# A fused recurrent and mixture-of-experts layer on eight cores: routed rows transposed by the DMA queue of SyncE instead of by TensorE

## What was changed

Tile i's transpose is now a DMA of SyncE, `dma_start_transpose` from `xs` (SBUF) to `xsT` (SBUF), in the new function `turn`. The PE transposes of these tiles, their PSUM bank and the ScalarE copy are gone. `xsT` has three buffers instead of two, and `xs` four instead of five. `turn(i + 3)` is issued once the matmuls of tile i are done, and it stands ahead of the store of tile i in SyncE's order. The gather of tile i waits for the transpose of tile i - 4 as well as for its `z`. The three loads of experts 6, 5 and 7 from `escr` are issued by ScalarE, after its last tanh, instead of by SyncE.

```diff
@@ -65,7 +65,6 @@
         B_T[_n + 1].append(("w", _w))
 B_T[1].append(("gate", 0))
 B_T[4].append(("rank", 0))
-B_T[30].append(("s", 0))
 
 
 EV = []
@@ -73,7 +72,6 @@
     EV += A_T[_u]
 for _n in range(32):
     EV += B_T[_n]
-EV += [("s", i) for i in range(1, NT)]
 EV += [("rms", b) for b in range(4)]
 EVN = {key: e for e, key in enumerate(EV)}
 
@@ -190,7 +188,8 @@
         nb = at("nb", [128, NX], F32, 128 * KB + 128 * 13)
         da = [at(f"da{i}", [128, 32], F32, 130 * KB + 128 * i) for i in range(6)]
 
-        xsT = [at(f"xsT{i}", [128, NCH, 128], BF16, (164 + 2 * i) * KB) for i in range(2)]
+        xsT_off = [164, 166, 176]
+        xsT = [at(f"xsT{i}", [128, NCH, 128], BF16, xsT_off[i] * KB) for i in range(3)]
         z = [at(f"z{i}", [128, D], F32, (168 + 4 * i) * KB) for i in range(2)]
 
         woT = at("woT", [128, NCH, D], BF16, 180 * KB)
@@ -200,8 +199,8 @@
         hb_off = [196, 198, 178]
         hb = [at(f"hb{i}", [128, D], BF16, hb_off[i] * KB) for i in range(3)]
         q = [at(f"q{i}", [128, D], BF16, (200 + 2 * i) * KB) for i in range(2)]
-        xs_off = [200, 202, 160, 162, 176]
-        xs = [at(f"xs{i}", [128, D], BF16, xs_off[i] * KB) for i in range(5)]
+        xs_off = [200, 202, 160, 162]
+        xs = [at(f"xs{i}", [128, D], BF16, xs_off[i] * KB) for i in range(4)]
         cur = [204 * KB]
 
         def tail(name, shape, dt):
@@ -279,7 +278,8 @@
             sem(s) for s in ("gate_dve", "oh_done", "rank_dve", "slot_done", "te_done"))
         ex_cast = [sem(f"ex_cast{e}") for e in range(5, 8)]
         ex_in = [sem(f"ex_in{e}") for e in range(8)]
-        xs_in = [sem(f"xs_in{i}") for i in range(5)]
+        xs_in = [sem(f"xs_in{i}") for i in range(4)]
+        xsT_in = [sem(f"xsT_in{i}") for i in range(3)]
         e_mm, z_done, h_done = sem("e_mm"), sem("z_done"), sem("h_done")
         hs_out = [sem(f"hs_out{i}") for i in range(3)]
         xres_in = [sem(f"xres_in{i}") for i in range(16)]
@@ -382,18 +382,24 @@
             sync.dma_start(smap[:], map_h[:, 0:1].rearrange("(p i) o -> p (i o)", p=128)).then_inc(map_in, 16)
             for n in range(23, NW):
                 load_w(n)
+            def turn(i):
+                if i >= 3:
+                    sync.wait_ge(e_mm, 2 * (i - 2))
+                sync.wait_ge(xs_in[i % 4], 16 * (i // 4 + 1))
+                sync.dma_start_transpose(xsT[i % 3][:], xs[i % 4][:]).then_inc(xsT_in[i % 3], 16)
+
+            sync.wait_ge(r_mm, 24)
+            turn(0)
+            turn(1)
             sync.wait_ge(r_mm, 32)
-            for e in (6, 5, 7):
-                if e == 5:
-                    sync.wait_ge(y_done, 32)
-                sync.wait_ge(ex_cast[e - 5], 16 * 8)
-                sync.dma_start(arena8[:, e * 16384:(e + 1) * 16384].bitcast(BF16), escr_h[e - 5]).then_inc(ex_in[e], 16)
-
+            turn(2)
             def load_res(t):
                 sync.wait_ge(e_mm, 2 * (16 + t // 4))
                 sync.dma_start(xres[t][:], xmain_h[t * 128:(t + 1) * 128, :]).then_inc(xres_in[t], 16)
 
             for i in range(NT):
+                if i + 3 < NT:
+                    turn(i + 3)
                 sync.wait_ge(h_done, i + 1)
                 sync.dma_start(hs_h[i * 128:(i + 1) * 128, :], hb[i % 3][:]).then_inc(hs_out[i % 3], 16)
                 if i >= 16:
@@ -435,11 +441,12 @@
                                      ewt_h[e, kc * 128:(kc + 1) * 128, :]).then_inc(ex_cast[e - 5], 16)
 
             def gather_xs(i):
-                if i >= 5:
-                    gpsimd.wait_ge(z_done, i - 4)
+                if i >= 4:
+                    gpsimd.wait_ge(z_done, i - 3)
+                    gpsimd.wait_ge(xsT_in[(i - 4) % 3], 16 * ((i - 4) // 3 + 1))
                 gpsimd.indirect_dma_start(
-                    out=xs[i % 5][:], out_offset=None, in_=xn_h[:, :],
-                    in_offset=bass.IndirectOffsetOnAxis(ap=smap[:, i:i + 1], axis=0)).then_inc(xs_in[i % 5], 16)
+                    out=xs[i % 4][:], out_offset=None, in_=xn_h[:, :],
+                    in_offset=bass.IndirectOffsetOnAxis(ap=smap[:, i:i + 1], axis=0)).then_inc(xs_in[i % 4], 16)
 
             for t in range(4, NX):
                 if NORM[t] == "P":
@@ -709,10 +716,10 @@
 
             for i in range(NT):
                 vector.wait_ge(e_mm, 2 * i + 2)
-                vector.wait_ge(xs_in[i % 5], 16 * (i // 5 + 1))
+                vector.wait_ge(xs_in[i % 4], 16 * (i // 4 + 1))
                 if i >= 2:
                     vector.wait_ge(h_done, i - 1)
-                vector.tensor_tensor(z[i % 2][:], pair(i), xs[i % 5][:], ALU.add).then_inc(z_done, 1)
+                vector.tensor_tensor(z[i % 2][:], pair(i), xs[i % 4][:], ALU.add).then_inc(z_done, 1)
             for t in range(16):
                 vector.wait_ge(wo_mm, t + 1)
                 vector.wait_ge(rms_out, t // 4 + 1)
@@ -776,10 +783,8 @@
                 src = tbank16(key).rearrange("p (k o) -> p k o", k=NCH)
                 if kind == "x":
                     dst = xg[i // 4][:, :, (i % 4) * 128:(i % 4 + 1) * 128]
-                elif kind == "w":
+                else:
                     dst = wkvr[WSEQ[i]][:]
-                else:
-                    dst = xsT[i % 2][:]
                 scalar.copy(dst, src).then_inc(free_sem(key), 1)
 
             rstds(0)
@@ -810,9 +815,7 @@
             for n in range(32):
                 c, g = BU[n]
                 for key in B_T[n]:
-                    if key[0] == "s" or (key[0] == "w" and WSEQ[key[1]][0] == "r"):
-                        if key[0] == "s":
-                            scalar.wait_ge(r_mm, 24)
+                    if key[0] == "w" and WSEQ[key[1]][0] == "r":
                         evict(key)
                 for w in B_ABS[n]:
                     row_abs(w)
@@ -829,16 +832,18 @@
                 if n == 27:
                     scalar.preload_act_table_set("silu_and_others")
 
+            for e in (6, 5, 7):
+                if e == 5:
+                    scalar.wait_ge(y_done, 32)
+                scalar.wait_ge(ex_cast[e - 5], 16 * 8)
+                scalar.dma_start(arena8[:, e * 16384:(e + 1) * 16384].bitcast(BF16), escr_h[e - 5]).then_inc(ex_in[e], 16)
+
             def square(t):
                 if t >= 4:
                     full(scalar, ("rms", t // 4 - 1))
                 scalar.activation(sq[t % 4][:], yall[:, :, t * 128:(t + 1) * 128], AF.Square).then_inc(sq_done, 1)
 
             for i in range(NT):
-                if i + 1 < NT:
-                    if i >= 1:
-                        scalar.wait_ge(e_mm, 2 * i)
-                    evict(("s", i + 1))
                 scalar.wait_ge(z_done, i + 1)
                 if i >= 3:
                     scalar.wait_ge(hs_out[i % 3], 16 * (i // 3))
@@ -885,16 +890,13 @@
                 if kind == "x":
                     normed(tensor, i)
                     src = xnt[i % 8]
-                elif kind == "w":
+                else:
                     m, c = WSEQ[i]
                     if m == "o":
                         tensor.wait_ge(w_osc, c + 1)
                     else:
                         tensor.wait_ge(w_tern, i + 1)
                     src = q[i % 2]
-                else:
-                    tensor.wait_ge(xs_in[i % 5], 16 * (i // 5 + 1))
-                    src = xs[i % 5]
                 claim(key)
                 tb = tbank16(key)
                 for kc in range(NCH):
@@ -968,8 +970,6 @@
 
             ereg = tensor.alloc_register("expert_rows")
             for i in range(NT):
-                if i + 1 < NT:
-                    transposes(("s", i + 1))
                 if i == 0:
                     tensor.wait_ge(te_done, 1)
                 tensor.reg_load(ereg, tei[0:1, i:i + 1])
@@ -985,11 +985,11 @@
                     tensor.wait_ge(th_done, 32)
                 else:
                     tensor.wait_ge(z_done, i - 2)
-                await_freed([("s", i)])
+                tensor.wait_ge(xsT_in[i % 3], 16 * (i // 3 + 1))
                 for nh in range(2):
                     for kc in range(NCH):
                         rows = arena8[:, bass.ds(off + (kc * D + nh * 512) * 2, 1024)].bitcast(BF16)
-                        inst = tensor.matmul(bank(PAIR[i % 3][nh]), xsT[i % 2][:, kc, :], rows,
+                        inst = tensor.matmul(bank(PAIR[i % 3][nh]), xsT[i % 3][:, kc, :], rows,
                                              start=(kc == 0), stop=(kc == NCH - 1))
                         tensor.free_register(bass.RegisterHandle(inst.ins.ins[0].regref, ereg.engine))
                     inst.then_inc(e_mm, 1)
```

## What the kernel has to compute

```python
xn = _layernorm(x, axis=-1)                        # x: (4, 4096, 1024) float32
# recurrent branch: r, k, v by ternary-weight projections, a decayed
# cumulative sum of k*v, rmsnorm, and the projection by Wo
s = _L0_attn_ref(xn, Wr, Wk, Wv, Wo, decay, ln_w)
# expert branch: each row goes to one of 8 experts
scores = jnp.einsum('bsh,eh->bse', xn, gate_w)
chosen = jnp.argmax(scores, axis=-1)
onehot = jax.nn.one_hot(chosen, 8)
expert_out = jnp.einsum('bsh,efh->bsef', xn, expert_w)
g = _silu(xn + jnp.einsum('bsef,bse->bsf', expert_out, onehot))
out = x + s * g
```

## The kernel as it stood

| | before |
|---|---|
| time, median of 3 runs | 577.98 us (577.58 to 580.75) |
| profiled execution, its own time | 580.31 us |
| span of that execution (slowest of 8 cores) | 578.8 us (564.8 to 578.8) |
| PE, DVE, ACT, POOL busy | 84%, 62%, 39%, 25% |
| PE transposes of `xs`, first and last start | 403.8 and 501.3 us |
| DMA, mean over the span | 164 GB/s |

### Profiler output for the unedited kernel

The page is one execution under the profiler, slowest core; times in us unless marked ns, Lnnn a source line. Parts: engine busy times, 40 slices in busy tenths (PEclk is TensorE's granted clock), DMA queues, the critical chain, the costliest instruction groups (busy, mean ns, idle before and its releaser), DMA issues.

```text
span 578.8 us, 9383 instructions; the slowest of 8 cores (564.8 to 578.8 us)
## 1 busy us (share of the span) xinstructions
PE 485.3 (84%) x2873; PEld 239.8 (41%) x2873; DVE 357.5 (62%) x528; ACT 228.1 (39%) x305; POOL 142.1 (25%) x153
## 2 busy tenths in 40 slices
PE   0386966888999999888298888999958999989995
PEld 0233533444455554333144444444423555434442
DVE  5684888666388648784588888676211323316586
ACT  3764552526568613231333331122404455472200
POOL 0033073094000440389100004100201222023350
PEclk9996998899999989989599999999978999989999
DMA  7966336237963699605999916500992446978985
GB/s 231 324 242 178 109 108 200 96 109 158 256 207 123 154 176 158 82 3 79 237 133 141 153 24 95 124 1 1 260 318 94 146 129 120 234 243 253 333 312 216
DMA packets 33775, 94.93 MB, mean 164 GB/s; under 512 B 5120, under 2 KB 5248, under 8 KB 33344
## 3 DMA queue, kind: packets, MB, share of 16 engines
q1 hardware_dynamic: 20880, 67.33, 35.4%
q0 software_dynamic: 12848, 27.02, 29.2%
HBM read 92.47 MB, written 24.92 MB: 203 GB/s over the span
## 4 chain that ended last, share of the span: by engine, by line
PE 49%; DMA 14%; DVE 12%; issue 11%; POOL 8%; ACT 4%; SPq 1%; DVEq 1%; ACTq 0%; POOLq 0%
PE ps L906 24%; PE ps L992 12%; PE ps L1022 8%; POOL xnt L424 4%; DMA hsrows<-hb 4%; PE ps L901 4%; DMA wst<-wv 4%; POOL slotmap L460 3%; DVE kg L602 2%; DMA wst<-wo 2%; DVE tneg L532 2%; DMA xst<-xmain 2%; DMA hg<-hsrows,slot 2%; DVE kg L596 1%; DVE kg L591 1%
## 5 line engine op out<-in xcount | busy, mean ns | idle before, releaser
L906 PE MATMUL ps<-xg,wk 128*128 128x512 bf16 x512 | 131.4, 403 | 7.4 <-ACT xg L783 3.6
L906 PE MATMUL ps<-xg,wv 128*128 128x512 bf16 x512 | 123.2, 384 | 0.0
L992 PE MATMUL ps<-arena,xsT 128*128 x368 | 87.2, 392 | 5.0 <-ACT xsT L783 4.6
L906 PEld LDWEIGHTS ps<-xg,wv 128*128 128x128 bf16 x512 | 51.0, 100 | 63.9 <-issue 6.2
L906 PEld LDWEIGHTS ps<-xg,wk 128*128 128x128 bf16 x512 | 50.3, 102 | 64.1 <-issue 18.8
L715 DVE TENSOR_TENSOR z<-ps,xs 128x1024 f32<-128x1024 f32 x23 | 28.2, 1225 | 76.6 <-PE ps L992 76.6
L825 ACT ACTIVATE th<-ps,hwr 128x512 f32<-128x512 f32 x32 | 21.9, 683 | 106.8 <-PE ps L906 106.8
L906 PE MATMUL ps<-xg,wr 128*128 128x512 bf16 x256 | 60.5, 379 | 0.0
L1022 PE MATMUL ps<-woT,yall 128*128 128x512 bf16 x256 | 57.7, 387 | 0.9 <-DVE ot L722 0.9
L992 PEld LDWEIGHTS ps<-arena,xsT 128*128 128x128 bf16 x368 | 36.3, 100 | 46.7 <-issue 11.2
L901 PE MATMUL ps<-cbs,xnt 128*128 128x128 bf16 x256 | 21.8, 239 | 38.6 <-DVE xnt L676 13.7
(11 more groups left out here) (109 smaller groups left out, 571.0 us busy)
## 6 DMA issues: line engine op xcount, KB each, us to landing
arena<-ewt POOLq DMA_DIRECT2D x40, 256.0 KB, 11.8
xst<-xpre SPq DMA_DIRECT2D x16, 512.0 KB, 9.6
xst<-xmain SPq DMA_DIRECT2D x16, 512.0 KB, 4.2
xres<-xmain SPq DMA_DIRECT2D x16, 512.0 KB, 10.6
out<-ot SPq DMA_DIRECT2D x16, 512.0 KB, 5.4
escr<-ewt POOLq DMA_DIRECT2D x24, 256.0 KB, 35.3
arena<-escr SPq DMA_DIRECT2D x3, 2048.0 KB, 19.9
hsrows<-hb SPq DMA_DIRECT2D x23, 256.0 KB, 2.7
```

The source lines that it names most:

```text
L906: inst = tensor.matmul(bank(b), wkvr[m, c][:, kc, :], xg[g][:, kc, :], start=(kc == 0), stop=(kc == NCH - 1))
L992: inst = tensor.matmul(bank(PAIR[i % 3][nh]), xsT[i % 2][:, kc, :], rows, start=(kc == 0), stop=(kc == NCH - 1))
```

## Expected

The prediction took the DMA transfers to become the limit of the steady expert stage, in place of TensorE. It summed 578 us before, +8 us steady and +2 us at the start to 588 us, range 566 to 620.

## Timing with the edit

The kernel now needs 1.9% more time.

| | before | after |
|---|---|---|
| time, median | 579.37 us (577.58 to 581.3, 4 runs) | 593.3 us (588.91 to 594.45, 4 runs) |
| ratio after to before | | 1.0187, 95% interval 1.0132 to 1.0241 |
| span of the profiled execution, slowest core | 578.8 us | 592.7 us |
| expert stage, mean of 8 cores | 103.3 us | 112.6 us |
| expert stage, slowest core | 104.3 us | 118.5 us |

It starts at about the same time in both (404.1 us before and 403.6 us after, on the slowest core); the whole loss lies in it. The slowest core decides: from the slowest core before to the slowest after, the stage grew by 14.2 us, in the mean of the cores by 9.4.

A forecast was written before the change was run, and what follows sets the result against it.

The forecast's parts named there:

- the direction: Whole kernel: the change makes it slower, chance 0.58, against 0.33 for faster and 0.09 for within half a per cent.
- The saving: Steady expert stage, TensorE: removed transposes (0.45 us a tile) give back about 10 us over 23 tiles if transfers stay hidden.
- The steady cost: Steady expert stage: transfers become the limit at 4.3 to 4.4 us a tile, about +8 us over some 18 tiles.
- The loop that the forecast named as a second check: Four xs buffers: matmuls, z, gather and transpose stay under 3.45 us a tile only for transposes below about 5.3 us.
- The start of the stage: Start of expert stage: 6 MB of loads compete with gathers and transposes, and the fifth gather starts later; together +2 us.

## Afterwards

### Why the direction was right, and which terms of the sum were not

The forecast was 588 us, slower, range 566 to 620; measured were 593.3 us, a ratio of 1.0187 (1.0132 to 1.0241).

- **The saving was right.** TensorE's transposes cost 0.45 us in each period of 3.90 us, so 23 tiles had 10.3 us to give. They are gone, and with six `xs` buffers instead of four the tiles did run at 3.45 us, from 435 to 473 us.
- **The steady cost had the wrong limit.** The forecast put the engine time of a transpose at 2.4 us, three times that of a store, so that the DMA engines would be the limit at 4.3 to 4.4 us a tile, +8 us. No run shows these 2.4 us. Alone on the engines (expert loads left out, 401 to 402.8 us) the packets of one transpose took 74.3% of 16 engines, 1.3 us. Under load it was more: from 448 to 496 us SyncE's queue had 58.7% of 16 engines; less 0.8 us for each of 12 stores that leaves 18.6 us for about 12.5 transposes, 1.5 us each. All transfers together took 3.4 us a tile (87% of 48 us), and with six `xs` buffers the pace fell to 3.45 us a tile. So the engines were busy but not the limit.
- **The loop that the forecast named as a second check was the limit**: `z` of a tile frees a buffer, the gather fills it, the transfer transposes it, the matmuls follow, over four buffers. It was expected to reach 3.90 us a tile at a transpose of 7.1 us. It measured 15.47 us for four tiles, 3.87 a tile, at transposes of 3.1 to 5.3 us, because the gathers landed in 4.7 to 6.2 us in the loop instead of the 3.7 put in, and some 0.7 us pass between `z` and the gather. With the waits near the end, TensorE waited 10.6 us for `xsT` outside the first wait (mean of 8 cores). The saving of 10.3 us was thus used up: about 0 here, not +8.
- **The start of the stage was put at +2 us and holds the main part of the loss.** There TensorE waited 16.7 us for the transpose of tile 2 (mean of 8 cores, 15.1 to 19.3), against 10.7 us of waits in the whole stage before and 6.8 with the loads moved alone. The forecast named the competition of 6 MB with gathers and transposes, but priced it far too low.

Two terms were off in opposite directions: the steady part has about 8 us too much, and the start, put at +2 us, holds most of the 13.9 us measured. That the sum of 588 us came within 6 us of the time is therefore in part luck; what held is the saving, the loop and the direction.

**The main cause**: the transposes of the first tiles are issued together with the 6 MB of expert loads and do not get through. The first, issued in 1.23 us, landed after 25.9 us, and the second held SyncE for 19.46 us; with the loads left out each was issued in 1.22 us, and TensorE waited for neither. With the loads left out of both kernels the transfers cost 7 us (ratios 0.9871 and 0.9744); with the loads on ScalarE in both they cost 15.5 us (1.0187 and 0.9921). So about 8 us of the loss exist only with the loads. The intervals of the four ratios leave 1 to 15 us for this difference, but the stage itself, in the mean of 8 cores, says the same more sharply: the transfers lengthen it by 14.6 us with the loads and by 4.2 without. The other 7 us are the waits of the loop and of the transposes beside the loads of `xres` near the end, which ate the saving; how these 7 us divide was not measured in full. Six `xs` buffers took about 7 us off (1.0187 to 1.0066).

Why so small a transfer waits so long: it is short of turns more than of bytes. A transpose needs about 1,050 packets of 256 bytes, the three loads together have 432 packets of 14.6 KB in the mean. From 409 to 424 us the queue of the transposes and that of the loads sent 280 packets each, 0.07 MB and 4.06 MB. One packet for one packet, the transpose of tile 2 can't end before the loads have, and it landed at 429.82 us. The Trainium skill, "DMA: Bandwidth & Descriptors", section "Rules for kernel authors", says that transfers issued from two engines go through packet-interleaved rings on the same DMA engines. The trace agrees, with the 280 packets of each. With 2 KB packets in the loads and the same bytes the transpose of tile 2 was through 5.7 us after its issue and the second was issued in 1.22 us. But that second one still took until 425 us beside some 1,000 packets of the loads, and the time of the kernel hardly changed (590.71 us, ratio 1.0156, 1.0102 to 1.0211). So the size of the packets explains the first wait; that smaller ones repair the loss is not shown.

The move of the loads by itself was no part of the loss. Alone it gained 0.8% (0.9921, 0.9879 to 0.9963). The 1.9% is this gain and the 2.7% of the transposes together. Whether the transposes would have cost less with the loads left on SyncE's queue was not run.

The clock adds a little. While TensorE waited for tile 2 on the slowest core the granted clock fell to 0.50 (418 to 430 us), the lower level of 1.2 GHz, and the tile after the wait took 6.52 us for its 16 matmuls, later ones 3.63. Before, the tile after a shorter wait took 5.30 us, so this is worth about 1 us against the kernel before. The slowest core counts as well: the stage grew by 9.4 us in the mean but by 13.6 from the longest core before to the longest after, as the cores now lie further apart (107.7 to 118.5 us, before 100.0 to 104.9).

### What to carry to other kernels

Before work is moved from a compute engine to a DMA queue, follow the loop that its buffer closes, with durations under load: here 0.45 us of TensorE time became 3 to 5 us of latency in a four-buffer loop, and the period stayed where it was. Look also at what else is in flight when the transfer is issued: a transfer of many small packets crawls beside one of large packets, even if it has a small part of the bytes and the large ones come from another engine's queue; here the two queues sent 280 packets each in 15 us. Cutting the large transfer into small ones has a price of its own, on the engine that issues it.

### What the runs showed of the hardware that was not expected

- A transpose of 128x1024 bf16 from SBUF to SBUF went out as about 1,050 packets. Alone on the engines they took 1.3 us of all 16, under load 1.5 us by the shares of the queues; a plain store of the same size took 0.8 us. It landed in 3.1 to 5.5 us in the chain after the start, and in 15.66 us once beside the loads of `xres`. To issue it keeps SyncE for 1.24 us, to issue the store for 0.3 to 0.5 us in most cases.
- Two queues with work for the same engines sent one packet for one packet, 256 bytes against 14.6 KB: 280 and 280 in 15 us, 0.07 MB and 4.06 MB.
- To issue a transfer can stall its engine for long: 19.46 us for one transpose beside the expert loads, 7.11 us for one beside the loads of `xres`, and 18.70 us of ScalarE for 24 loads of 256 KB, against 3.06 us for the same bytes in three.
- The times of a queue's packets can add up to more than the engines have: 104% of 16 engines from 437 to 480 us with six `xs` buffers, while TensorE ran without a wait.
